# Item features taken as they arrive, loads moved to the end of the first pass, and the edge unit put into the ring

**Profile.** The page is one execution under the profiler, slowest core; times in us unless marked ns, Lnnn a source line. Parts: engine busy times, 40 slices in busy tenths (PEclk is TensorE's granted clock), DMA queues, the critical chain, the costliest instruction groups (busy, mean ns, idle before and its releaser), DMA issues.

```text
span 2298.3 us, 32419 instructions
## 1 busy us (share of the span) xinstructions
PE 2252.5 (98%) x10082; PEld 1803.2 (78%) x10082; DVE 2041.4 (89%) x3062; ACT 1647.6 (72%) x1921; POOL 1002.7 (44%) x574
## 2 busy tenths in 40 slices
PE   7999999999999999999999999999999999999998
PEld 5567776877788888888888888888897888888876
DVE  7899999998999999889888787878787999999998
ACT  4466666776887788777777676666677877777886
POOL 2557766876565566455454554545430000000001
PEclk9999999999999999999999999999999999999999
DMA  8888887887787777677676665657589999999998
GB/s 283 294 320 301 283 308 279 283 304 266 267 288 258 250 263 261 223 251 239 219 244 212 222 231 192 237 189 238 176 278 340 407 404 391 404 396 400 400 402 316
DMA packets 193008, 661.99 MB, mean 288 GB/s; under 512 B 22514, under 2 KB 23074, under 8 KB 192836
## 3 DMA queue, kind: packets, MB, share of 16 engines
q1 hardware_dynamic: 174944, 620.45, 75.5%
q10 hardware_dynamic: 12964, 23.48, 3.0%
q0 software_dynamic: 4928, 16.01, 1.8%
HBM read 641.74 MB, written 16.01 MB: 286 GB/s over the span
## 4 chain that ended last, share of the span: by engine, by line
PE 79%; DVE 8%; issue 5%; DMA 5%; ACT 1%; POOL 1%; ACTq 0%; DVEq 0%; SPq 0%; POOLq 0%
PE z L844 49%; PE z L851 24%; DMA adj<-in_adj_main 4%; DVE acc L722 3%; PE z L835 2%; DVE adj_low L704 2%; POOL adj_low L383 1%; DMA x_in<-in_x 1%; ACT adj_high L499 1%; DVE x L691 1%; PE ps_r L878 1%; PE ps_r L897 1%; PE z L923 1%; PE ps_t L865 1%; PE ps_r L870 1%
## 5 line engine op out<-in xcount | busy, mean ns | idle before, releaser
L499 ACT ACTIVATE adj_high<-adj 128x1024 fp32r<-128x1024 f32 (+1 forms) x1116 | 1142.0, 1038 | 422.4 <-DMA adj<-in_adj_main 132.0
L383 POOL TENSOR_TENSOR adj_low<-adj,adj_high 128x1024 fp32r<-128x1024 f32 (+1 forms) x382 | 895.9, 2353 | 685.5 <-ACT adj_high L499 681.9
L722 DVE TENSOR_TENSOR acc<-acc,adj 128x512 f32<-128x512 f32 (+1 forms) x1494 | 907.4, 679 | 2.8 <-DMA adj<-in_adj_main 0.2
L844 PE MATMUL z<-adj_high,h_high 128*128 128x512 f32 (+1 forms) x1688 | 679.0, 403 | 5.5 <-ACT adj_high L499 3.4
L844 PE MATMUL z<-adj_high,h_low 128*128 128x512 f32 (+1 forms) x1688 | 647.9, 385 | 0.0
L704 DVE TENSOR_TENSOR adj_low<-adj,adj_high 128x1024 fp32r<-128x1024 f32 (+1 forms) x412 | 487.1, 1214 | 50.1 <-ACT adj_high L499 36.7
L704 DVE TENSOR_TENSOR adj_low<-adj,ps_high 128x1024 fp32r<-128x1024 f32 (+1 forms) x322 | 381.8, 1186 | 163.5 <-PE z L851 119.7
L851 PE MATMUL z<-adj_low,h_high 128*128 128x512 f32 (+1 forms) x1688 | 514.4, 386 | 5.3 <-POOL adj_low L383 2.7
L844 PE MATMUL z<-adj_high,s_high 128*128 128x512 f32 (+1 forms) x1280 | 494.4, 387 | 1.2 <-ACT adj_high L499 1.0
L844 PE MATMUL z<-adj_high,s_low 128*128 128x512 f32 (+1 forms) x1280 | 492.2, 386 | 0.0
L508 ACT ACTIVATE ps_high<-adj 128x1024 fp32r<-128x1024 f32 (+2 forms) x342 | 331.0, 968 | 153.9 <-DVE adj_low L704 83.1
(11 more groups left out here) (104 smaller groups left out, 1032.7 us busy)
## 6 DMA issues: line engine op xcount, KB each, us to landing
adj<-in_adj_main SPq DMA_DIRECT2D x1146, 512.0 KB, 5.1
adj<-in_adj_rest SPq DMA_DIRECT2D x46, 272.0 KB, 3.0
x_in<-in_x ACTq DMA_DIRECT2D x40, 256.0 KB, 4.7
adj<-in_item_t SPq DMA_DIRECT2D x10, 512.0 KB, 6.6
x_dram<-x ACTq DMA_DIRECT2D x20, 256.0 KB, 3.6
out_dram<-normed POOLq DMA_DIRECT2D x19, 256.0 KB, 5.6
part_dram<-part ACTq DMA_DIRECT2D x18, 256.0 KB, 2.2
x<-x_dram POOLq DMA_DIRECT2D x10, 256.0 KB, 6.3
```

What stands on the lines that cost most here:

```text
L383: pool.tensor_tensor(low(t), raw(t), high(t).bitcast(F32), ALU.subtract).then_inc(pool_lows, 1)
L499: act.activation(high(t), raw(t), ACT.Copy).then_inc(highs_made, 1)
L722: dve.tensor_tensor(acc[:, at], acc[:, at], raw(t)[:, at], ALU.add).then_inc(row_sums, 1)
L844: last = pe.matmul(z[:, 0:w], chunk(features[k], first + i)[0:t.rows, :], high(t)[:, i * w:(i + 1) * w], start=starts and i == 0 and k == ...
```

**Starting point.**

| what | value |
|---|---|
| time, median of 3 runs | 2301.27 us |
| time of the profiled execution | 2300.41 us |
| span of the profiled execution | 2298.3 us |
| TensorE busy | 2252.5 us (98%) |
| VectorE busy | 2041.4 us (89%) |
| ScalarE busy | 1647.6 us (72%) |
| GpSimd busy | 1002.7 us (44%) |
| moved by DMA | 661.99 MB, mean 288 GB/s |
| `r_t<-z` (L531) of block 0 starts at | 105.3 us |
| `r_t<-z` (L531) of the last block starts at | 1704.5 us |

**Computes.**

```python
N = 10000; F = 128                      # adj is 10000 x 10000 fp32, x and items 10000 x 128
h = relu(layernorm(x))
item = item_feat @ W_item.T + b_item
x = x + relu(adj @ item + (h @ W_user.T + b_user))
h = relu(layernorm(x))
a = adj + eye(N); d = a.sum(axis=1) ** -0.5      # infinite values become 0
x = x + (d[:, None] * a * d[None, :]) @ (h @ W.T + b)
```

**Change tried.** Four things change.

- The items are loaded as they are (no product with `W_item` ahead of the first block), and each of their 20 tiles is loaded, rounded and subtracted just ahead of its use among the units of block 0. Because adj @ (item W^T + b) = (adj @ item) W^T + rowsum x b, `W_item` and its bias are applied behind the sum, once per block, in `mix`: 12 small fp32 matmuls that also give the degree. They replace the degree matmuls (4), the transposes back of the result (4) and the `W_user` product into `z1` (one, 512 columns).
- Loads of `x1`, `part` and the stored features for the second pass go into the places of item features whose last use is over (`room`), during the last block of the first pass.
- The high and low rows of the edge unit lie in a tile of the ring of low parts and no longer in a tile of their own; unit 39 is taken ahead of unit 38, and its product stands after the high products of unit 38.
- Places k of some small steps move.

```diff
-PIECES = 10
 RAW = 7
 RING = 4
 HELD = 16
+AHEAD_OF_LOADS = 6
 AHEAD = 3
 DENSE = 7
 NATIVES = [8, 7, 6, 5, 4, 3, 2, 1, 1, 1, 0, 0, 0, 0, 0, 0, 0, 0, 0, 0]
 NATIVE_ORDER = list(range(18, 10, -1))
-BACK = (21, 25, 29)
+BACK = (7, 17, 27)
...
-                for u in (2 * g, 2 * g + 1):
-                    pool = split and phase == 1 and u < UNITS - 1 and (u % 2 == 1 if b >= DENSE else splits % 3 != 0)
+                for u in (2 * g, 2 * g + 1) if g < LAST else (UNITS - 1, UNITS - 2):
+                    pool = split and phase == 1 and u < UNITS - 1 and (splits % 3 != 0 if 0 < b < DENSE else u % 2 == 1)
                     out.append(Unit(len(out), phase, b, u, split, splits if split else natives,
-                                    phase == 2 or g < known(b), pool, taken[pool], lows))
-                    lows += split and u < UNITS - 1
+                                    phase == 2 or g < known(b), pool, taken[pool], highs))
+                    highs += split and u < UNITS - 1
                     taken[pool] += split
...
+HIGHS = [t for t in SPLITS if not t.edge]
+ITEMS = column_blocks(0)
+
+
+def items_ahead(k):
+
+    return [] if k % 2 else range(BLOCKS)[k // 2 + (k > 0):k // 2 + 2]
...
+ROOMS = [2 * g + k for g in column_blocks(LAST) if LAST - HELD < g < LAST for k in range(2)]
+S_ROOMS, X1_ROOMS, PART_ROOMS = ROOMS[:LAST - HELD], ROOMS[LAST - HELD::2], ROOMS[LAST - HELD + 1::2]
...
+        def room_of(r):
+
+            at = (r % 2 * CHUNKS_OF_ALL + r // 2 * CHUNKS) * F
+            return room[:, at:at + CHUNKS * F]
+
+        def x1_of(t):
+            return room_of(X1_ROOMS[t % len(X1_ROOMS)])
+
+        def part_of(t):
+            return room_of(PART_ROOMS[(t - 1) % len(PART_ROOMS)])[:, 0:width(t)]
...
+        def mix_of(c, rows):
+
+            at = c // 2 * BLOCK + c % 2 * (1 + F)
+            return ps_x[0:rows, at:at + 1 + F]
+
...
         def high(t):
             if t.edge:
-                return packed[0:EDGE, 0:t.cols]
-            return adj_high[t.ring][0:t.rows, 0:t.cols]
+                return adj_low[t.low_ring][0:EDGE, 0:t.cols]
+            return adj_high[t.high_ring][:, 0:t.cols]
 
         def high_in_psum(t):
             return ps_high[0:t.rows, 0:t.cols]
 
         def low(t):
-            if t.edge:
-                return packed[LOW_ROWS, 0:t.cols]
-            return adj_low[t.low_ring][0:t.rows, 0:t.cols]
-
-        def wait_low_room(eng, t):
-
-            if t.edge:
-                at = EDGES.index(t)
-                if at:
-                    eng.wait_ge(highs_used, EDGES[at - 1].n + 1)
-            elif t.l >= RING:
-                eng.wait_ge(lows_used, t.l - RING + 1)
+            return adj_low[t.low_ring][LOW_ROWS if t.edge else slice(0, P), 0:t.cols]
+
+        def high_again(t):
+            return adj_low[t.low_ring][AGAIN_ROWS, 0:t.cols]
...
-            sp.dma_start(w_item, w_item_t).then_inc(w_item_in, 16)
-            for j in range(PIECES):
-                if j >= RAW:
-                    sp.wait_ge(h_mm, 2 * (j - RAW) + 2)
-                sp.dma_start(adj_sb[j % RAW][:, :], item_t[j]).then_inc(raw_in[j % RAW], 16)
-                if j == 0:
-                    for dst, src in ((wu[:, :], w_user_t), (wo[:, :], w_out_t), (bu[:, :], b_user)):
-                        sp.dma_start(dst, src).then_inc(consts_in, 16)
             for t in PLAN:
-                if t.at < RAW:
-                    sp.wait_ge(h_mm, min(2 * (PIECES + t.at - RAW) + 2, BLOCKS))
-                else:
+                if t.at < UNITS:
+                    for i in items_ahead(t.at):
+                        before = i - len(item_tmp)
+                        if before >= 0:
+                            sp.wait_ge(item_highs, before + 1)
+                            sp.wait_ge(item_lows, before + 1)
+                            if ITEMS[before] in NATIVE_ORDER:
+                                sp.wait_ge(whole_in[ITEMS[before]], landed(1))
+                        sp.dma_start(raw_items(i)[:, :], items[ITEMS[i]]).then_inc(items_in[i % len(item_tmp)], 16)
+                if t.at >= RAW:
                     before = PLAN[t.at - RAW]
                     if before.phase == 1:
                         sp.wait_ge(row_sums, 2 * before.at + 2)
@@ -365,21 +400,28 @@
...
+            def item_low(i):
+                pool.wait_ge(item_highs, i + 1)
+                rows, lo, hi = spans(ITEMS[i])[0]
+                at = slice(ITEMS[i] * CHUNKS * F + lo, ITEMS[i] * CHUNKS * F + hi)
+                pool.tensor_tensor(h_low[0:rows, at], raw_items(i)[0:rows, lo:hi], h_high[0:rows, at].bitcast(F32),
+                                   ALU.subtract).then_inc(item_lows, 1)
...
-            for t in range(2):
-                if t:
-                    pool.wait_ge(S["sup_mm"], done(LAST))
-                    pool.dma_start(part_of[t % 2][:, 0:width(t)], part_dram[t][:, 0:width(t)]).then_inc(part_in[t % 2], 16)
-                pool.dma_start(x1_of[t % 2][:, :], x1_dram[t]).then_inc(x1_in[t % 2], 16)
             for t in range(BLOCKS):
-                if t + 2 < BLOCKS:
+                after = t + len(PART_ROOMS)
+                if t and after < BLOCKS:
+                    pool.wait_ge(S["part_stored"], landed(after))
                     pool.wait_ge(S["zt_made"], done(t))
-                    pool.dma_start(part_of[t % 2][:, 0:width(t + 2)], part_dram[t + 2][:, 0:width(t + 2)]).then_inc(
-                        part_in[t % 2], 16)
+                    pool.dma_start(part_of(after), part_dram[after][:, 0:width(after)]).then_inc(
+                        late_part_in[after], 16)
                 pool.wait_ge(S["out_made"], done(t))
                 for rows, lo, hi in spans(t):
                     pool.dma_start(out[t][0:rows, lo:hi], normed[0:rows, lo:hi]).then_inc(S["out_stored"], 16)
-                if t + 2 < BLOCKS:
-                    pool.dma_start(x1_of[t % 2][:, :], x1_dram[t + 2]).then_inc(x1_in[t % 2], 16)
+                after = t + len(X1_ROOMS)
+                if after < BLOCKS:
+                    pool.wait_ge(S["x1_stored"], landed(after + 1))
+                    pool.dma_start(x1_of(after), x1_dram[after]).then_inc(late_x1_in[after], 16)
...
+            def item_high(i):
+                g = ITEMS[i]
+                act.wait_ge(items_in[i % len(item_tmp)], landed(i // len(item_tmp) + 1))
+                if g in NATIVE_ORDER:
+                    act.dma_start(whole_of(g), raw_items(i)[:, :]).then_inc(whole_in[g], 16)
                 for rows, lo, hi in spans(g):
                     at = slice(g * CHUNKS * F + lo, g * CHUNKS * F + hi)
                     if rows == EDGE:
-                        act.wait_ge(zeros_set, 2)
-                        act.activation(h_high[LOW_ROWS, at], tmp[0:rows, lo:hi], ACT.Copy)
-                    last = act.activation(h_high[0:rows, at], tmp[0:rows, lo:hi], ACT.Copy)
-                last.then_inc(h_high_made, 1)
-                if g in NATIVE_ORDER:
-                    act.dma_start(whole_of(g), tmp[:, :]).then_inc(whole_in[g % len(h_tmp)], 16)
-            act.wait_ge(consts_in, 48)
-            act.wait_ge(h_low_made, BLOCKS)
-            for i, s in enumerate(whole_in):
-                act.wait_ge(s, landed(sum(g % len(h_tmp) == i for g in NATIVE_ORDER)))
-            act.dma_start(x_in[:, :], x[0]).then_inc(S["xu_in"], 16)
+                        zero_chunk(h_high[:, at])
+                        act.wait_ge(zeros_set, 1)
+                        act.activation(h_high[LOW_ROWS, at], raw_items(i)[0:rows, lo:hi], ACT.Copy)
+                    last = act.activation(h_high[0:rows, at], raw_items(i)[0:rows, lo:hi], ACT.Copy)
+                last.then_inc(item_highs, 1)
...
             def round_up(t):
                 act.wait_ge(raw_in[t.slot], landed(t.loads))
-                if t.n >= RING:
-                    act.wait_ge(highs_used, t.n - RING + 1)
-                    wait_low(act, SPLITS[t.n - RING])
                 if t.edge:
-                    wait_low_room(act, t)
-                    act.activation(packed[AGAIN_ROWS, 0:t.cols], raw(t), ACT.Copy)
+                    act.wait_ge(lows_used, t.n - RING + 1)
+                    act.activation(high_again(t), raw(t), ACT.Copy)
+                elif t.h >= RING:
+                    act.wait_ge(highs_used, t.h - RING + 1)
+                    wait_low(act, HIGHS[t.h - RING])
                 act.activation(high(t), raw(t), ACT.Copy).then_inc(highs_made, 1)
...
-                    act.wait_ge(S["r_turned"], done(e - 1))
-                act.activation(r_t[:, 0:width(e)], z1[:, 0:width(e)], ACT.Relu, bias=bu[:, 0:1]).then_inc(
-                    S["r_relu"], 1)
+                    act.wait_ge(S["sup_mm"], done(e - 1))
+                act.activation(r_t[:, 0:width(e)], z1[:, 0:width(e)], ACT.Copy).then_inc(S["z_taken"], 1)
...
+            def load_s(i):
+                act.wait_ge(S["s_stored"], landed(i + 1))
```

(157 more changed lines are left out.)

252 lines of the change are left out of this document (125 added, 127 removed).

**Predicted.** Bound by stage: serial item preparation, then block 0 with TensorE, VectorE and transfers nearly full, then a transfer-full second pass. Terms -25 -14 +12 +3 -6 = -30 us gave 2271 us, range 2252 to 2291.

**Outcome.** The edit saved 0.63% of the run time.

The kernel after takes 2285.36 us (median of 5 runs, 2284.52 to 2287.2) beside 2301.2 us before (5 runs): ratio 0.9937, 95% interval 0.9922 to 0.9953. That is 14.5 us less by the ratio; the forecast was 30. The spans of the profiled executions differ by about as much, 2298.3 - 2282.7 = 15.6 us, so their blocks can be laid side by side.

The account below looks back on a forecast made before the run.

Parts of the forecast that it names:

- forecast 25: Block 0, first pass: item matmuls and their wait removed, so the block ends near 80 us, not 105; 25 us gained.
- The step that failed most: Second pass: 29 loads (7.6 MB) moved to the end of the first pass, 19 us at 397 GB/s, counted as 14.
- little slack: Second pass: transfers full, TensorE with little slack too, so only a few per cent of that stage can come back.
- strongest way to end slower: Block 0 past 100 us on item rounding, second pass held by TensorE, small matmuls remain: about 2308 us; slower 0.06.
- The small products: Each block: 12 small fp32 matmuls, 3.2 us, replace nine old products, 2.6 us; 12 us over 20 blocks.
- VectorE's extra pass: Each block: one added VectorE pass, costing perhaps 3 us in all.
- The edge unit: Edge product: sheds most of its 8.2 us idle, 6 us gained.
- forecast 9: Remaining per-block terms: +12 us small matmuls, +3 us VectorE pass, -6 us edge product idle.

**Why the direction was right and the size half of it.**

**Main cause.** The time fell because the first adjacency block no longer waits for the item features. They used to be computed ahead of it; the first adjacency unit was copied at 37.56 us, after the change at 7.14 us. Block 0 of the first pass ended at 84.1 us instead of 105.3, and block 2 at 226.1 instead of 250.8: 24.7 us ahead, where I had forecast 25. No run has this part of the change alone, but the two traces show the lead at the block where it arises. That a gain in block 0 reaches the end was shown by leaving out 16 of the 20 item loads: block 0 then ended another 6.8 us earlier, and the span was 6.8 us shorter (5 us by the medians). It shows too that block 0 is now held by transfers, as forecast (share 1.03 at 402 GB/s). The first unit came 3 us later than I said and the block ended 4 us later. That the lead still came to 25 in this pair of executions owes something to luck: block 1 gave 3.4 us, because TensorE's granted clock fell in it before the change (mean 0.93) and not after (1.00). In another execution with the same first pass as before, block 0 ended at 108.2 us and block 1 took 69.1; there the lead was 24.1 us at once and 24.4 at block 2.

**The step that failed most: "At 397 GB/s that is 19 us; since TensorE soon becomes the limit, I count 14 us".** It priced the 29 loads (7.6 MB) taken out of the second pass by their bytes, and so took transfers that look full for the limit of that pass. They are not: with 36 loads (9.4 MB) left out of the second pass of the kernel before, it took only 3.4 us less (ratio 0.9985), and with the part and x1 loads put back into the second pass, the kernel after took 3 us more (ratio 0.995 against 0.9937). Block 3 of that pass took 45.60 us in all of before, after and the run without loads, at 400, 396 and 387 GB/s. What fits this pace is TensorE: it is busy for all of the 45.60 us and waits 2.5 us in the whole second pass after the change. The step from block to block can't tell the two apart: two units fewer make a block 2.7 us shorter (45.6, then 42.9), 1.35 us a unit, and a unit is six products but also 0.52 MB, which is 1.3 us at 397 GB/s. Leaving bytes out alone is what decides it. Only in the short blocks at the end did they count: blocks 12 to 17 took 92.4 us before, 90.0 without the loads, 89.7 after the change and 97.4 with the part and x1 loads put back.

In the table the second pass gave 2282.7 - 1697.2 = 585.5 against 593.8 us, 8.3 us less, and the last block of the first pass, which now carries the loads, took 2.9 us more: 5.4 us net instead of 14. Of the 8.3, 4.9 us came in its first two blocks (2.5 to 4.9 over the executions with this second pass) and stayed when the part and x1 loads were put back; the early loads and new places of the stored features are the likely reason, but weren't tried alone. The prediction had named the point twice, as the little slack that TensorE has there and, in its strongest way to end slower, as a second pass that "turns out to be held by TensorE"; that half of the rival came true. The question to ask was whether a block's time follows its products or its bytes.

**The small products, roughly right.** Forecast: 3.2 us a block for the new twelve, 2.6 for the old nine, 12 us in all. With eight of the twelve left out, a block in which TensorE is busy throughout (number 17) took 99.6 us instead of 101.3 to 101.4: 0.22 us each, 2.7 us for twelve. The same block took 101.0 us before, so the swap costs 0.4 us there, 8 us over 20 blocks at most, and less in early blocks, where TensorE isn't the limit. The busy sums of the new rows (0.39 us each) would have misled much more. Both prices were somewhat high (0.26 against 0.22 us for a new product), and part of that cancels in the difference.

**VectorE's extra pass, about right.** I counted 3 us for one more VectorE pass a block. With one pass instead of two the kernel took 2280.2 us instead of 2285.36, ratio 0.9909 instead of 0.9937: 4 us in the profiled executions and 6 by the ratios, measured on different chips.

**The edge unit failed too.** I had counted 6 us for most of the 8.2 us that TensorE waits ahead of the edge product. The wait was shed, and most of the time was not. With this reordering alone the kernel before took 2297.99 against 2299.67 us, ratio 0.9989 (0.9979 to 1.0), some 2.5 us. Of TensorE's waits up to 900 us, 7.5 us for the edge went, 2.6 came at the starts of blocks and 1.1 at low parts, and blocks 11 to 14 became 2.8 us longer. A wait in one line isn't worth its length where other engines of the same block are as close behind.

**What stays open.** Blocks 11 to 14 took 376.2 us after the change and 368.2 before. Four times 0.4 us are the small products, and 2.8 us came with the edge unit's order when that was changed alone. Another 1.6 us is a fall of TensorE's granted clock: every profiled execution with the new first pass has one in block 12 or 13, and none with the old one. With one VectorE pass instead of two it came in block 13 and no longer in block 12; block 12 then took 92.9 us instead of 94.5, and block 13 95.8 instead of 94.3. That leaves some 2 us without a shown cause. TensorE waits about 4.8 us in these four blocks until ScalarE has read the sum, instead of 2.1 before and 3.6 with the edge unit's order alone. At the start of block 12 its last product ended at 947.06 us; the trace shows what ScalarE did until it had read the sum.

```profile
947.08 1.04 ACT L535 ACTIVATE adj_high<-adj 128x1024 fp32r<-128x1024 f32 x1
948.02 0.58 ACT L557 ACTIVATE fold<-acc 128x512 f32<-128x512 f32 x1
948.50 0.59 ACT L566 ACTIVATE r_t<-z 128x512 f32<-128x512 f32 x1
...
949.14 0.50 PE L885 MATMUL z<-adj_high,h_high 128*128 128x512 f32 x1 [2.08 <-ACT r_t L566]
```

So ScalarE rounds one more unit of the next block and copies half of the row sums before it reads the sum for which TensorE stands. Neither 1.3 us a block of work taken from VectorE nor the removal of 33.6 us of VectorE's waits altered these waits, so they aren't VectorE's lateness. Whether an earlier reading of the sum would end them, and whether the edge rows in the ring of low tiles have a part in them, wasn't tried.

Summed from the profiled executions: -24.7 to the end of block 2, +14.5 from there to the end of block 18 (forecast 9), +2.9 in block 19 and -8.3 in the second pass (forecast -14 together), which is -15.6 us. Of the 14 us missing from the forecast about 9 lie with the transfers of the second pass and about 5.5 with the first pass, chiefly the edge unit (2.5 us instead of 6) and blocks 11 to 14.

**What to carry to other kernels.**

- Serial work at the head of a kernel can be folded into the first block. Here 30 us of it were worth 21 at the end of that block and 25 two blocks on: the block became bound by transfers and took 9 us longer. A gain in that block reached the end of the kernel, all or most of it.
- Full transfers don't prove a stage bound by transfers, and a block that has fewer products and fewer bytes than the last doesn't say which of the two it follows. Leave some bytes out alone: 9.4 MB less were worth 3.4 us here, not 24.
- Price a small product by a block that its engine fills, with and without it, not by busy sums; and don't count a wait that is shed at its length: 7.5 us of waits were worth some 2.5 here.

**What was unexpected of the hardware.**

In the same 45.60 us the transfers moved 400, 396 or 387 GB/s, and their share read 1.02, 1.02 and 1.00; block 1 of the second pass after the change moved 406 at 1.03. So a share of 1.00 says neither that more couldn't be moved nor that the transfers set the pace. My reading, which no run tests, is that with loads queued seven units ahead the share shows that requests stand in the queues. The Trainium skill (Perfetto Trace Analysis, section Identifying the Most-Contended Engine) says that for DMA the use of HBM bandwidth is to be taken and not occupancy, "since 16 DMA engines make occupancy misleading". This trace agrees that occupancy misleads, by the numbers above.

The same shape of product was recorded with 0.26 us of busy time in one group (20.6 us for 78) and 0.39 us in another (30.1 us for 78), while leaving eight of them out of a block saved 0.22 us each.

Between the first block and the last, TensorE's granted clock fell twice after the change, in blocks 6 and 12 of the first pass. At the start of block 12 the engine stood for 2.1 us waiting for ScalarE, and some 2 us later it ran at half speed (1.2 instead of 2.4 GHz) for a while; the window holds both:

```profile
947.00:955.00 8.00, 5.92 (x20) 4.65 (x20) 7.28 (x18) 6.47 (x9) 3.58 (x3) 0.79 0.53 189
```

The granted clock averaged 0.79 here, and block 12 is the one of blocks 11 to 14 that lost most against the kernel before: 94.5 instead of 91.4 us. Before the change the waits there were 1.0 us, with the edge unit's order alone 1.7, and the clock didn't fall in these blocks; but after a wait of 2.1 us it did not always fall either: it fell in only one of blocks 12 and 13, though TensorE waited 2.1 us at the starts of both.
